# An attention and FFN megakernel: plain hidden order, paired group sums, a scaled context and later LoRA low parts

**Trace summary.** One profiled execution on the slowest core, in us unless ns is written; L12 is line 12 of the kernel. 1 busy time (PEld: TensorE's weight loads), 2 busy tenths in 40 slices (PEclk: granted clock), 3 DMA queues, 4 the chain that ended last, 5 costly groups with the idle time before them and its releaser, 6 DMA issues.

```text
span 183.5 us, 3585 instructions; the slowest of 8 cores (182.1 to 183.5 us)
## 1 busy us (share of the span) xinstructions
PE 170.2 (93%) x989; PEld 134.2 (73%) x989; DVE 130.9 (71%) x207; ACT 106.6 (58%) x284; POOL 85.7 (47%) x102
## 2 busy tenths in 40 slices
PE   5799999799999999999999999979899988898992
PEld 5689798658769588696794546768788876866891
DVE  0397765389887898896958498999998457654431
ACT  3276968667968868789365642245275826751210
POOL 2102463735494544844077741774017068599100
PEclk9999999999999999999999999999999999999999
DMA  3999999999999999999969941753029300000001
GB/s 68 299 315 321 315 338 288 351 283 358 248 300 318 279 283 314 254 245 256 321 177 300 287 148 50 219 178 117 0 86 330 100 4 0 0 5 2 0 0 61
DMA packets 10967, 35.86 MB, mean 195 GB/s; under 512 B 1675, under 2 KB 2653, under 8 KB 10563
## 3 DMA queue, kind: packets, MB, share of 16 engines
q1 hardware_dynamic: 8835, 27.16, 48.4%
q0 software_dynamic: 2112, 8.46, 16.0%
HBM read 35.22 MB, written 0.39 MB: 194 GB/s over the span
## 4 chain that ended last, share of the span: by engine, by line
PE 72%; DVE 10%; issue 7%; ACT 3%; POOL 2%; DMA 2%; DVEq 0%; ACTq 0%; POOLq 0%
PE bank L599 14%; PE bank L532 13%; PE bank L515 9%; PE bank L707 5%; PE bank L471 4%; PE bank L590 4%; PE bank L557 3%; PE bank L668 2%; DMA xacc<-x 2%; PE bank L564 2%; PE bank L860 2%; PE bank L809 2%; PE bank L795 2%; PE bank L895 2%; PE bank L878 2%
## 5 line engine op out<-in xcount | busy, mean ns | idle before, releaser
L599 PE MATMUL bank<-ring,aoT 128*128 128x512 f32 x64 | 30.5, 596 | 1.1 <-ACT aoT L921 0.9
L532 PE MATMUL bank<-wkv,kvT 128*128 128x256 f32 x192 | 25.4, 289 | 0.6 <-DVE wkv L280 0.6
L515 PE MATMUL bank<-wq,kvT 128*128 128x512 f32 x96 | 25.5, 404 | 0.0
L532 PEld LDWEIGHTS bank<-wkv,kvT 128*128 128x128 f32 x192 | 23.8, 191 | 1.3 <-issue 1.0
L471 PE MATMUL bank<-ident 128*128 128x128 f32 x110 | 17.3, 302 | 3.0 <-POOL ident L1479 2.0
L471 PEld LDWEIGHTS bank<-ident 128*128 128x128 f32 x110 | 15.5, 211 | 5.7 <-issue 5.5
L515 PEld LDWEIGHTS bank<-wq,kvT 128*128 128x128 f32 x96 | 17.0, 189 | 3.0
L280 DVE TENSOR_TENSOR wq<-ring,wq 128x1024 fp32r<-128x1024 f32 x15 | 18.3, 1218 | 0.9 <-ACT wq L276 0.8
L599 PEld LDWEIGHTS bank<-ring,aoT 128*128 128x128 f32 x64 | 10.9, 190 | 9.5 <-issue 9.4
L322 POOL DMA_INDIRECT dn_raw<-down_s,idx x12 | 15.8, 1319 | 3.8 <-issue 3.8
L377 POOL TENSOR_TENSOR lora_w_lo<-lora_raw,lora_w_hi 128x512 fp32r<-128x512 f32 x12 | 15.9, 1363 | 2.4 <-ACT lora_w_hi L367 2.4
(11 more groups left out here) (179 smaller groups left out, 360.1 us busy)
## 6 DMA issues: line engine op xcount, KB each, us to landing
ring<-wo SPq DMA_DIRECT2D x16, 512.0 KB, 8.6
ring<-wq SPq DMA_DIRECT2D x15, 512.0 KB, 10.2
ring<-wkv SPq DMA_DIRECT2D x8, 512.0 KB, 11.7
lora_raw<-ldown SPq DMA_DIRECT2D x1, 1024.0 KB, 7.1
lora_raw<-worgT SPq DMA_DIRECT2D x1, 1024.0 KB, 5.9
lora_raw<-lup SPq DMA_DIRECT2D x1, 1024.0 KB, 9.0
packed<-gu_q SPq DMA_DIRECT2D x2, 344.0 KB, 13.8
ring<-wq SPq DMA_DIRECT2D x2, 256.0 KB, 5.7
```

The source lines that it names most:

```text
L515: mm = pe.matmul(query_bank(j)[:, :], kvT[:, l, kt, 1:3, :], wq[:, j % 2, r, kt, :], start=(kt == 0 and n == 0), stop=(kt == KT - 1 and n ...
L532: mm = pe.matmul(b_kv[:, b * 256:(b + 1) * 256], kvT[:, l, kt, 2 * b:2 * b + 2, :], wkv[:, r, kt, :], start=(kt == 0 and n == 0), stop=(kt ...
L599: mm = pe.matmul(b_res[:, :], aoT[j % 2][:, h, :, :], piece_raw(kind, j)[:, (h % 2) * D:(h % 2 + 1) * D], start=False, stop=(j == UNITS - ...
```

**Timings so far.**

- time, median of 3 runs: 186.53 us (185.3 to 189.01)
- the profiled execution: 185.01 us, span of its slowest core 183.5 us
- PE, PEld busy: 170.2 us (93%), 134.2 us (73%)
- DVE, ACT, POOL busy: 130.9 us (71%), 106.6 us (58%), 85.7 us (47%)
- chain that ended last: PE 72%, DVE 10%, issue 7%, ACT 3%, POOL 2%, DMA 2%
- granted TensorE clock of the cores: 0.998 to 1.0

**Computes.**

```python
x = x + L0_xattn(_layernorm(x), ctx, Wq, Wk, Wv, Wo, q_norm_w, k_norm_w)
x = x + L0_ffn(_layernorm(x), ...)       # W[k,n] = scales[g_idx[k],n] * (w4[k,n] - (z4[g_idx[k],n]+1))
                                         # h = silu(xf @ Wg) * (xf @ Wu);  out = h @ Wd,  512 -> 1376 -> 512
x = x + L1_xattn(ctx, _layernorm(x), ctx)  # scores = einsum('bcn,bcm->bnm', k, q)/sqrt(64); softmax; einsum('bnm,bcm->bcn')
x = x + L1_ffn(_layernorm(x), W_org, lora_down, lora_up, lora_keys, Wq)
                                         # x @ W_org.T + sum_e softmax(mean(x) Wq keys)_e * (x @ down_e) @ up_e
```

**Change tried.**

- The packed weights of the down product are laid out on the host so that the hidden block stays in column order: VectorE makes it in one operation, and the transposes read every fourth column.
- The group sums multiply a 128-column one-hot table with the high and low activations side by side (256 columns), into two PSUM regions; ScalarE copies the sums in two pieces (the fourth band of 32 rows takes the low half), VectorE makes the low band, and the zero-point table has a fourth band (12 transfers, before 9).
- The lists of ScalarE and VectorE in the FFN are reordered; the sums' low band and the first two hidden blocks stand earlier.
- The third norm's factor multiplies the context rather than the activations; the activations are only centred, by VectorE.
- GpSimd makes two LoRA low parts between the third norm and the probabilities, before four, and eight behind them, before six.

```diff
-ZROWS = 96
+ZROWS = 128
-            for n, part in enumerate((HI, HI, LO)):
+            for n, part in enumerate((HI, HI, LO, HI)):
...
-                for part in (HI, LO):
-                    mm = pe.matmul(to, onehots[0:rows, col, :], parts[part], start=(first and n == 0 and part == HI),
-                                   stop=(last and n == len(tiles_) - 1 and part == LO))
+                mm = pe.matmul(to, onehots[0:rows, col, :], parts, start=(first and n == 0),
+                               stop=(last and n == len(tiles_) - 1))
...
                 mm = pe.transpose(b_hT[c][0:rows, s * P:(s + 1) * P],
-                                  hid[:, CHUNKS[c][0] + s * rows:CHUNKS[c][0] + (s + 1) * rows], ident[:, :])
+                                  hid[:, first + s:first + w:HALF_PACK], ident[:, :])
...
+        def act_group_sums(act, m):
+            for rows, part in ((slice(96, ZROWS), LO), (slice(0, 96), HI)):
+                act.activation(ngrp[rows, m, :], b_sums[m][rows, part * P:(part + 1) * P], ACT.Copy, scale=-1.0).then_inc(s_nhi, 1)
...
         def act_ffn(act):
-            for i in range(GU_PIECES, GU_PIECES + 2):
-                ffn_hi(act, i)
+            ffn_hi(act, GU_PIECES)
             act.wait_ge(s_grp, 1)
-            act.activation(ngrp[0:ZROWS, 0, :], b_grp[0:ZROWS, 0:P], ACT.Copy, scale=-1.0).then_inc(s_nhi, 1)
+            act_group_sums(act, 0)
+            ffn_hi(act, GU_PIECES + 1)
+            act_silu(act, 0)
             ffn_hi(act, GU_PIECES + 2)
-            act_silu(act, 0)
+            act_silu(act, 1)
             ffn_hi(act, GU_PIECES + 3)
-            act_silu(act, 1)
             act_hidden(act, 0)
-            ffn_hi(act, GU_PIECES + 4)
             act_silu(act, 2)
             act_hidden(act, 1)
             act.wait_ge(s_gu, 6)
             lora_hi(act, 0)
+            ffn_hi(act, GU_PIECES + 4)
             act_hidden(act, 2)
             ffn_hi(act, GU_PIECES + 5)
-            act.wait_ge(s_ctx, 16)
-            act.activation(kS[:, HI, :], ctx_raw[:, :], ACT.Copy).then_inc(s_khi, 1)
...
         def act_channel(act):
-            for n in range(2):
-                half = slice(n * HALF_D, (n + 1) * HALF_D)
-                act.wait_ge(s_xn, n + 2)
-                act.activation(qS[:, HI, half], b_xq[n][:, half], ACT.Copy).then_inc(s_qShi, 1)
+            act.wait_ge(s_ctx, 16)
+            act.wait_ge(s_rstd, 6)
+            for cols in KEY_COLUMNS:
+                act.activation(kS[:, HI, cols], ctx_raw[:, cols], ACT.Copy, scale=rstd[:, 2, 1:2]).then_inc(s_khi, 1)
...
         def dve_silu(dve, c):
-            for h in range(2):
-                hidden = dve.scalar_tensor_tensor(
-                    hid[:, first:first + w].rearrange("p (j h q) -> p h j q", h=2, j=HALF_PACK)[:, h],
-                    nibbles(gact[:, first:first + w])[:, h], by_rstd[:, 1:2], nibbles(b_up[c][:, 0:w])[:, h], ALU.mult, ALU.mult)
-            hidden.then_inc(s_hid, 1)
+            dve.scalar_tensor_tensor(hid[:, first:first + w], gact[:, first:first + w], by_rstd[:, 1:2], b_up[c][:, 0:w],
+                                     ALU.mult, ALU.mult).then_inc(s_hid, 1)
...
         def dve_ffn(dve):
             ffn_scaled(dve, GU_PIECES + 1)
+            dve_group_sums_lo(dve, 0)
             ffn_lo(dve, GU_PIECES)
             ffn_nibbles(dve, GU_PIECES + 2)
-            dve.wait_ge(s_nhi, 1)
-            dve.scalar_tensor_tensor(ngrp[32:64, 0, :], b_grp[32:64, 0:P], -1.0, ngrp[32:64, 0, :].bitcast(F32),
-                                     ALU.mult, ALU.subtract).then_inc(s_nlo, 1)
             ffn_scaled(dve, GU_PIECES + 2)
             ffn_lo(dve, GU_PIECES + 1)
+            dve_silu(dve, 0)
             ffn_nibbles(dve, GU_PIECES + 3)
             ffn_scaled(dve, GU_PIECES + 3)
             ffn_lo(dve, GU_PIECES + 2)
-            dve_silu(dve, 0)
+            dve_silu(dve, 1)
+            dve_hidden_lo(dve, 0)
             ffn_nibbles(dve, GU_PIECES + 4)
             ffn_lo(dve, GU_PIECES + 3)
-            ffn_scaled(dve, GU_PIECES + 4)
-            dve_silu(dve, 1)
-            dve_hidden_lo(dve, 0)
-            ffn_lo(dve, GU_PIECES + 4)
-            ffn_nibbles(dve, GU_PIECES + 5)
             dve_silu(dve, 2)
             dve_hidden_lo(dve, 1)
+            ffn_scaled(dve, GU_PIECES + 4)
+            ffn_nibbles(dve, GU_PIECES + 5)
+            ffn_lo(dve, GU_PIECES + 4)
             ffn_scaled(dve, GU_PIECES + 5)
             dve_hidden_lo(dve, 2)
             ffn_lo(dve, GU_PIECES + 5)
-            dve.wait_ge(s_khi, 1)
-            dve.tensor_tensor(kS[:, LO, :], ctx_raw[:, :], kS[:, HI, :].bitcast(F32), ALU.subtract).then_inc(s_klo, 1)
...
+            dve_group_sums_lo(dve, 1)
...
         def dve_channel(dve):
             ln_stats(dve, 2, b_res)
-            for n in range(2):
-                ln_apply(dve, 2, b_xq[n][:, half], b_res[:, half])
-            for n in range(2):
-                dve.wait_ge(s_qShi, n + 1)
-                dve.tensor_tensor(qS[:, LO, half], b_xq[n][:, half], qS[:, HI, half].bitcast(F32), ALU.subtract).then_inc(s_qSlo, 1)
+            dve.tensor_scalar(qS[:, HI, :], b_res[:, :], mv[:, 2, 0:1], None, ALU.subtract).then_inc(s_qShi, 1)
+            dve.scalar_tensor_tensor(qS[:, LO, :], b_res[:, :], mv[:, 2, 0:1], qS[:, HI, :].bitcast(F32),
+                                     ALU.subtract, ALU.subtract).then_inc(s_qSlo, 1)
+            for n, cols in enumerate(KEY_COLUMNS):
+                dve.wait_ge(s_khi, n + 1)
+                dve.scalar_tensor_tensor(kS[:, LO, cols], ctx_raw[:, cols], rstd[:, 2, 1:2], kS[:, HI, cols].bitcast(F32),
+                                         ALU.mult, ALU.subtract).then_inc(s_klo, 1)
...
             lora_lo(pool, 0, 2)
             ln_power(pool, 2)
-            lora_lo(pool, 2, 6)
+            pool.wait_ge(s_klo, 2)
+            lora_lo(pool, 2, 4)
             for t in range(2 * KT):
                 if t not in SCALED_IN_TURN + (NORM_ON_ACT,):
                     channel_norm(pool, t)
-            lora_lo(pool, 6, 12)
+            lora_lo(pool, 4, 12)
             ln_power(pool, 3)
```

More of the change, by code:

```diff
@@ L149, in build_program @@
         ngrp = at(116576, "ngrp", [P, 2, P], F32R)
-        row_table = at(119040, "row_table", [P, 26], I32)
+        row_table = at(119168, "row_table", [P, 26], I32)
         idx_raw, norm_raw = row_table[:, 0:20], row_table[:, 24:26].bitcast(F32)
@@ L165, in build_program @@
         z_part = at(131872, "z_part", [P, 2, 16 * PACK], F32R)
-        nib = at(135392, "nib", [P, F], U16)
-        group_i = at(135392, "group_i", [P, ZROWS], I32)
+        nib = at(136928, "nib", [P, F], U16)
+        group_i = at(136928, "group_i", [P, ZROWS], I32)
         gu_early = at(140896, "gu_early", [P, EARLY_GU, 2, F], F32R)
@@ L233, in build_program @@
         b_q, b_kv, b_tq, b_tk, b_s, b_tp, b_pv, b_res = bank
-        b_gate, b_up, b_misc, b_grp = bank[0:3], bank[3:6], bank[6], bank[6]
+        b_gate, b_up = bank[0:3], bank[3:6]
+        b_sums = [bank[6][:, 2 * P * m:2 * P * (m + 1)] for m in range(2)]
         b_hT, b_wk2 = bank[0:3], bank[6]
-        b_xq = (bank[2], bank[4])
         b_x2, b_x4 = (bank[6], bank[5]), (bank[4], bank[5])
@@ L686, in pe_gate_up @@
                 pe.wait_ge(s_nlo, 1)
-                pe.wait_ge(s_zback, 16 * 9)
+                pe.wait_ge(s_zback, 16 * 12)
             for m in range(2):
@@ L694, in pe_turn_hidden @@
             rows = DOWN_ROWS[c]
+            first, w = CHUNKS[c]
             for s in range(HALF_PACK):
-                mm = pe.transpose(b_hT[c][0:rows, s * P:(s + 1) * P],
-                                  hid[:, CHUNKS[c][0] + s * rows:CHUNKS[c][0] + (s + 1) * rows], ident[:, :])
+                mm = pe.transpose(b_hT[c][0:rows, s * P:(s + 1) * P], hid[:, first + s:first + w:HALF_PACK], ident[:, :])
             mm.then_inc(s_th2, 1)
@@ L713, in pe_group_sums_gate_up @@
             pe.wait_ge(s_onehot, 3)
-            group_sums(pe, b_grp[0:ZROWS, 0:P], onehot,
-                       [(j, P, (x2T[:, HI, j, :], x2T[:, LO, j, :])) for j in range(HALF_PACK)]).then_inc(s_grp, 1)
+            group_sums(pe, b_sums[0], onehot, [(j, P, x2T[:, :, j, :]) for j in range(HALF_PACK)]).then_inc(s_grp, 1)
         def pe_group_sums_down(pe, c):
@@ L721, in pe_group_sums_down @@
             rows = DOWN_ROWS[c]
-            return group_sums(pe, b_grp[0:ZROWS, 2 * P:3 * P], onehot_dn,
-                              [(4 * c + s, rows, (hT[c][0:rows, HI, s, :], hT[c][0:rows, LO, s, :])) for s in range(HALF_PACK)],
+            return group_sums(pe, b_sums[1], onehot_dn, [(4 * c + s, rows, hT[c][0:rows, :, s, :]) for s in range(HALF_PACK)],
                               first=(c == 0), last=(c == 2))
@@ L758, in pe_channel_scores @@
                 pe.wait_ge(s_e1, 2)
-            for k, (l, r) in enumerate(((HI, HI), (LO, HI), (HI, LO))):
+            if n == 1:
+                pe.wait_ge(s_khi, 2)
```

(66 more changed lines are left out.)

**Outcome.** Slower: a run takes 1.5% more time than it did.

The changed kernel took 188.85 us (median of 4 runs, 187.98 to 188.9); the kernel before took 186.09 us beside it (4 runs, 185.3 to 189.01). The ratio is 1.0146, 95% interval 1.0105 to 1.0188: slower by 1.5%, where 183.7 us had been forecast. The times are medians of all executions, while the ratios leave out those that the record marks as slowed, such as one of 208.64 us of the kernel before, so the two can differ a little.

What follows compares the result with a forecast made beforehand. TensorE was taken to bound the FFN. FFN 2.1 plus scores 1.3 minus routing wait 1.1 gives 2.3 us; with half a microsecond for VectorE, 186.5 becomes 183.7 us, range 181.8 to 185.5.

Steps and rivals of the forecast that it cites:

- The waits of the FFN: TensorE in the FFN: 1.0 us for the group sums' low part and 0.6 us for the first hidden block vanish, 1.6 us.
- 0.13 each was forecast: Group sums: four 256-column matmuls replace eight 128-column ones, four times, saving 0.13 us each time, 0.5 us in all.
- the 2.1 forecast: Whole FFN gain: 1.6 us of waits gone plus 0.5 us from shorter group sums.
- Half a microsecond more: Extra gain added to the sum because VectorE is relieved of 0.6 us per hidden block.
- The channel scores: Channel attention: first scores start near 149.7 instead of 150.99, after one ScalarE copy behind the norm; 1.3 us gained.
- The price of two more LoRA low parts behind the probabilities: Near the end: 2.5 us more GpSimd work makes TensorE wait about 1.1 us at the routing.
- 172.0 was forecast: GpSimd, beginning 1.3 us earlier with two more low parts, ends 1.2 us later, near 172.0.
- The unfavourable case: Down products starved by as much as saved, transposes 1 us dearer, routing stalled 2 us: near 188 us; slower given 0.05.

**Why the prediction was wrong.**

The forecast was 183.7 us from 186.5; the kernel went from 186.09 to 188.85 us. The main cause: the change gives TensorE two idle places that it had not had before, 1.7 us in the middle of the last down products and 1.5 us ahead of the routing scores, and behind such a place the granted clock of some cores falls from 1.00 to 0.50, from 2.4 to 1.2 GHz, while the slowest core sets the time. In the profiled execution one core fell, behind the first, and its span is 186.2 us where the other seven have 182.1 to 183.1.

Each of the two is enough by itself to make the kernel slower than before. With GpSimd's old division of its LoRA low parts put back, the routing's wait was gone and the 1.7 us one stayed: 187.82 us, ratio 1.0101 (1.0056 to 1.0146). With GpSimd's first low parts held until the last hidden block was done, the 1.7 us wait fell to 0.4 us and the routing's stayed: 187.55 us, ratio 1.0061 (1.0020 to 1.0101). Both edits together, which change only when GpSimd makes its LoRA low parts, gave 183.82 us with all eight cores of the profiled execution at full clock, ratio 0.9893 (0.9850 to 0.9935).

Point by point:

- *The waits of the FFN: "I expect both waits gone: 1.6 us."* The waits of 1.0 us (low part of the group sums) and 0.6 us (first hidden block) are gone, and the group sums are shorter, two of them by 0.17 and 0.18 us (0.13 each was forecast). But from the first gate product to the zero points' product at the end of the down products, core 4 goes from 31.2 to 30.1 us, 1.1 less and not the 2.1 forecast. Here are these two places in the kernel before, then in the changed one (start us, us, operation):

```profile
115.47 4.42 PE L668 MATMUL bank<-gu_early,x2T 128*128 128x512 f32 x18
...
146.68 0.40 PE L751 MATMUL bank<-zs,ngrp 96*128 96x512 f32 x1
```

```profile
115.99 4.42 PE L667 MATMUL bank<-gu_early,x2T 128*128 128x512 f32 x18
...
146.12 0.47 PE L748 MATMUL bank<-zs,ngrp 128*128 128x512 f32 x1
```

This is the step that failed: TensorE got ahead of VectorE, and only the steps that had been late were looked at, not the next one in VectorE's list; the sum put a new wait behind them at nothing. The last hidden block's low part was not late before (made at 140.69 us, with TensorE needing it about 143); now TensorE wants it at 141.1 and gets it at 142.8, a wait of 1.7 us. Without it the FFN would by this sum have given 2.8 us.
- *Half a microsecond more because VectorE is "relieved of 0.6 us per hidden block".* It was relieved: the two operations of 0.67 us became one of 0.75. It lost more: the last two nibble operations ran beside GpSimd's first LoRA low parts and took 2.49 us together instead of about 0.5. Before, they were done when GpSimd began, at 138.34 us; now GpSimd begins half a microsecond ahead of them. The kernel before already showed what such a meeting costs, in one VectorE operation (core 4, VectorE, then the second of GpSimd's low parts):

```profile
136.56 0.50 DVE L339 TENSOR_SCALAR nib<-packed_dn 88x512 uint16<-88x512 uint16 x2
...
139.15 1.57 DVE L346 TENSOR_TENSOR dn_raw<-nib,dn_raw 88x1024 f32<-88x1024 uint16 x1
140.69 0.69 DVE L1336 TENSOR_TENSOR hT<-bank,hT 88x512 fp32r<-88x512 f32 x1
```

```profile
139.59 2.29 POOL L377 TENSOR_TENSOR lora_w_lo<-lora_raw,lora_w_hi 128x512 fp32r<-128x512 f32 x1
```

The scaling step of 1.57 us takes 1.21 elsewhere. Holding GpSimd's low parts back only until the nibbles were done moved the delay to the next two VectorE operations, 1.93 and 2.30 us instead of 1.21, with a wait of 2.2 us; holding them back until the hidden block was done cut the wait to 0.4 us. The Trainium skill, page "SBUF — State Buffer", section "SBUF: two separate sides", says that VectorE and GpSimd share a pair of SBUF ports under an exclusive lock: a VectorE operation in a two-port mode or with two SBUF inputs and a GpSimd operation exclude each other for a whole instruction, so that the later one is blocked. The trace agrees: the operations that stretch read only SBUF and run beside GpSimd's, while the hidden block's low part, with one operand in PSUM, takes 0.69 us beside GpSimd in the lines above and 0.68 us where GpSimd is idle.
- *The clock, on which the forecast put no price.* It carried TensorE's clock over from the kernel before, in which no wait of the FFN cost it (the 1.0 and 0.6 us ones included). Behind the wait of 1.7 us core 6 had 0.50 of the clock for eight microseconds and more: its last twelve down products took 5.16 us, core 4's 2.95. With the wait filled with idle matmuls no core of the profiled execution lost its clock there. The Trainium skill, page "TensorE: Matmul & The Clock Gate", part 1, says that the gate sets the clock by how busy the array has been, half or full and nothing between. The 0.50 and 1.00 of the windows agree; values between them stand in windows in which the clock changed.
- *The channel scores, with the norm's factor moved to the context: "they can start near 149.7: 1.3 us."* They started at 149.75 on core 4, but 0.6 us of that is the earlier end of the FFN; from the FFN's last product to the first scores it was 3.6 us instead of 4.3, so the part was worth 0.7 us. That the start itself came out is luck, since 149.7 left out the 2.1 us that the same forecast took off the FFN. Between the norm and the scores stand identity matmuls that the kernel makes to keep TensorE busy, 0.9 us, which the estimate left out.
- *The price of two more LoRA low parts behind the probabilities: "it waits about 1.1 us" for the routing.* This mechanism was right and its size a little small: 1.5 us. That the scaled norm was ready at 172.1 us on core 4, where 172.0 was forecast, is luck for the same reason. The wait can also cost the clock, which the forecast did not say: with the first wait cut to 0.4 us and this one kept, five of eight cores fell at this place.
- *The unfavourable case, near 188 us, if VectorE's new order starved the down products by as much as it saves, the strided transposes cost 1 us more and the routing stalled 2 us.* The first and the last are what came, 1.7 and 1.5 us; the transposes cost nothing (0.63, 0.63 and 0.60 us for the three blocks in both kernels). These alone leave the cores at 182.1 to 183.1 us, where they stood before; what makes the kernel slower is the fallen clock, which this case did not name. So it had the right places, and its number is near by luck.

The cores without a fallen clock, 182.1 to 183.1 us against 182.1 to 183.5, show what the change is worth as it stands: nothing, since 1.7 and 1.5 us of new waits took back what it saved. The fallen clock makes that a loss. Left open: all cores have the same waits, and in the four executions one, six, seven and seven of them show a clock below 0.995; what decides which was not found. An earlier place of the last hidden block in VectorE's list was not tried.

**What to carry to other kernels.**

When a wait on the bounding engine is taken away, go down the lists of the engines that feed it to the next thing that it will want, at its new and earlier time, with the durations that those steps have beside GpSimd. Two VectorE operations that took 0.5 us alone took 2.5 us beside GpSimd here, and delaying GpSimd by one step only moved the collision; hold it until the step that the other engine waits for is done. A new wait of TensorE is priced twice on eight cores: its own length, and a clock that need fall on only one of them to set the time.

**What the runs showed of the hardware.**

A wait of 1.5 to 1.7 us on TensorE, in work that is dense on both sides, was enough for a granted clock of 0.50 on some cores; the waits of 1.0 and 0.6 us of the kernel before left it at full. It need not come: with the routing's wait removed and the other one at 2.2 us, seven of the eight cores of one execution kept 1.00. One fall cost a core about 3.3 us (186.2 against 182.9). Beside GpSimd's subtraction of 128x512 blocks in SBUF, VectorE operations that read only SBUF went from 0.5 to 2.49 us (two nibble operations) and from 1.21 to 1.57, 1.93 and 2.30 us; one with an operand in PSUM stayed at 0.69. A call of a matmul of 128 float32 columns on the identity counts as two records and 0.22 us: 28 records of 14 calls took from 140.60 to 143.64 us.
